# A fused transformer kernel: start-up loads split, two tiles normalised first, and the ramp into attention reordered

## The diff under test

The first loads are cut up and spread over two queues: tiles 0 and 1 of `X`, then the context in column halves, then tiles 2 and 3, then the rest. Tiles 0 and 1 are normalised and turned before the first product; the context's high and low parts are made in halves, all low parts on VectorE. The masks by segment and row move behind the first product, and the row index is got by turning `keyix` on TensorE instead of a multiplication and a sum on VectorE. A `Silu` is run on ScalarE early. The keys' latent values are kept in two tiles by token half, the first loaded while the last slots are worked on. GpSimd gathers tile 2's rows between the two powers, and its gathers and additions in attention take other places in the list. Some later steps (`TERNARY`, `MOMENTS`, `QUANTISE`, `bq_lo`) move too.

```diff
-                        "yk": ([P, 2, TOPK, D], F32), "kvT_hi": ([KVC, N], F32R), "kvT_lo": ([KVC, N], F32R)},
+                        "yk": ([P, 2, TOPK, D], F32), "kvT1": ([KVC, 2, HALF], F32R), "kvT0": ([KVC, 2, HALF], F32R)},
...
-        TERNARY = {3: 0, 15: 1, 27: 2}
+        TERNARY = {2: 0, 14: 1, 26: 2}
...
-        FETCH = {i: (4 + (i - 1) // TOPK, (i - 1) % TOPK) for i in range(1, 1 + 4 * TOPK)}
-        ADD_ROWS = {0: ((2, 0), (2, 1), (2, 2)), 1: ((3, 0), (3, 1), (3, 2)), 6: ((4, 0),), 7: ((4, 1), (4, 2)), 9: ((5, 0),),
-                    10: ((5, 1), (5, 2)), 14: ((6, 0),), 15: ((6, 1), (6, 2)), 17: ((7, 0),), 18: ((7, 1), (7, 2))}
-        COMBINE = {1: 2, 2: 3, 8: 4, 11: 5, 16: 6, 19: 7}
-        MOMENTS = {14: 0, 15: 1, 22: 2, 23: 3, 29: 4, 30: 5}
-        QUANTISE = {18: 0, 24: 1, 26: 2, 27: 3, 31: 4, 32: 5}
+        FETCH = {1: ((4, 0),), 2: ((4, 1),), 3: ((4, 2),), 4: ((4, 3),), 6: ((5, 0),), 7: ((5, 1),), 8: ((5, 2), (5, 3)),
+                 9: ((6, 0),), 11: ((6, 1), (6, 2)), 12: ((6, 3),), 14: ((7, 0),), 15: ((7, 1),), 16: ((7, 2), (7, 3))}
+        ADD_ROWS = {0: ((2, 0),), 1: ((2, 1), (2, 2)), 2: ((3, 0),), 3: ((3, 1), (3, 2)), 5: ((4, 0),), 6: ((4, 1),),
+                    7: ((4, 2),), 9: ((5, 0),), 10: ((5, 1), (5, 2)), 13: ((6, 0),), 14: ((6, 1),), 15: ((6, 2),),
+                    17: ((7, 0),), 18: ((7, 1), (7, 2))}
+        COMBINE = {2: 2, 3: 3, 8: 4, 11: 5, 16: 6, 19: 7}
+        MOMENTS = {17: 0, 18: 1, 24: 2, 25: 3, 29: 4, 30: 5}
+        QUANTISE = {22: 0, 26: 1, 27: 2, 28: 3, 31: 4, 32: 5}
...
         @block.sync
-            for i in range(2):
-                sp.dma_start(X[:, 4 * i:4 * i + 4, :], x_d[:, 4 * i:4 * i + 4, :]).then_inc(x_in[i], 16)
-                if i == 0:
+            load_x(0, 0, 2)
+            for z in range(2):
+                cols = slice(z * HALF, (z + 1) * HALF)
+                sp.dma_start(ctxT[:, 0, cols], ctxT_d[:, 0, cols]).then_inc(context_in[z], 16)
+                if z == 0:
                     sp.dma_start(tok[:, :], tok_d).then_inc(tokens_in, 16)
-                    sp.dma_start(seg[:, :], seg_d).then_inc(tokens_in, 16)
+            load_x(1, 2, NT // 2)
+            sp.dma_start(seg[:, :], seg_d).then_inc(x_in[2], 16)
+            load_x(2, NT // 2, NT)
...
+                if j == 43:
+                    sp.wait_ge(slots_turned_p, TILES)
+                    sp.wait_ge(slot_share_v, TILES)
+                    for x in range(2):
+                        sp.dma_start(kvT0[:, x, :].bitcast(F32), kv_keep[x, :, 0:HALF]).then_inc(kv_kept, 16)
             sp.wait_ge(mask_g, 3 * NT)
-            sp.dma_start(kvT_hi[:, :].bitcast(F32), kv_keep[0]).then_inc(kr_in, 16)
-            sp.dma_start(kvT_lo[:, :].bitcast(F32), kv_keep[1]).then_inc(kr_in, 16)
+            for x in range(2):
+                sp.dma_start(kvT1[:, x, :].bitcast(F32), kv_keep[x, :, HALF:N]).then_inc(kr_in, 16)
...
         @block.gpsimd
             pool.wait_ge(variance_v, 1)
-            power(0, 0, 1).then_inc(rstd_g, 1)
-            pool.wait_ge(context_high_a, 1)
-            lo(ctx_lo[:, 0, :], ctxT[:, 0, :], ctx_hi[:, 0, :]).then_inc(context_low_g, 1)
+            power(0, 0, 2).then_inc(rstd_g, 1)
             pool.wait_ge(variance_v, 2)
-            power(0, 1, NT // 2 - 1).then_inc(rstd_g, 1)
-            pool.wait_ge(variance_v, 3)
-            power(0, NT // 2, NT // 2).then_inc(rstd_g, 1)
+            power(0, 2, NT // 2 - 2).then_inc(rstd_g, 1)
...
-            for c in range(8):
+            for c in range(2):
+                lo_expert_gu(c)
+            pool.wait_ge(variance_v, 3)
+            power(0, NT // 2, NT // 2).then_inc(rstd_g, 1)
+            for c in range(2, 8):
                 lo_expert_gu(c)
...
-                if t >= 2:
+                if 2 <= t < 4:
                     pool.wait_ge(variance_v, norm_count(2, t - 2))
+                elif t >= 4:
+                    pool.wait_ge(rows_added_g, 3 * (t - TB - 1))
...
-            power2(0)
-            power2(1)
-            for t in range(TB, 2 * TB):
+            for t in range(TB):
+                power2(t)
                 for k in range(TOPK):
-                    gather(t, k)
+                    gather(TB + t, k)
...
         @block.scalar
-            act.dma_start(const[:, 0:K_COS], const_d[:, 0:K_COS]).then_inc(identity_in, 16)
-            for k in range(KD):
-                act.dma_start(ctxT[:, k, :], ctxT_d[:, k, :]).then_inc(context_in[k], 16)
+            act.dma_start(ident, const_d[:, K_ID:K_ID + P]).then_inc(identity_in, 16)
+            for z in range(2):
+                cols = slice(z * HALF, (z + 1) * HALF)
+                act.dma_start(ctxT[:, 1, cols], ctxT_d[:, 1, cols]).then_inc(context_in[z], 16)
+            act.dma_start(const[:, K_ONE:K_COS], const_d[:, K_ONE:K_COS]).then_inc(x_in[2], 16)
+            act.wait_ge(step_g, 1)
+            act.activation(fo[:, :], mhalf[:, :], ACT.Silu)
...
         @block.tensor (product1, first tile)
+                    if t == 0:
+                        pe.wait_ge(context_low_v, KD * (z + 1))
...
+                if i == 0:
+                    pe.wait_ge(x_in[2], 48)
+                    turn(bank[7][:, 0:P], keyix[:, 0:P]).then_inc(index_turned_p, 1)
...
         @block.vector
-            moments(0, 0)
-            dve.tensor_scalar(vare[:, 0, 0:1], mv[:, 0, 0, 1:2], EPS, None, ALU.add).then_inc(variance_v, 1)
-            dve.wait_ge(tokens_in, 32)
+            for t in range(2):
+                moments(0, t)
+            dve.tensor_scalar(vare[:, 0, 0:2], mv[:, 0, 0:2, 1], EPS, None, ALU.add).then_inc(variance_v, 1)
...
-            link(dve.tensor_tensor(hn[:, 2, 0:P], ident, keyix[:, 0:P], ALU.mult))
-            link(dve.tensor_reduce(rowix[:, :], hn[:, 2, 0:P], AX_X, ALU.add))
-            dve.tensor_scalar(upper[:, :], rowix[:, :], float(R), None, ALU.is_ge)
-            dve.tensor_scalar(tri[:, :], keyix[:, 0:P], rowix[:, 0:1], None, ALU.is_gt)
+                copy(rowix[:, :], bank[7][:, 0:1])
+                dve.tensor_scalar(upper[:, :], bank[7][:, 0:1], float(R), None, ALU.is_ge)
+                dve.tensor_tensor(tri[:, :], keyix[:, 0:P], bank[7][:, 0:P], ALU.is_gt)
...
-            norm1(0)
-            for t in range(1, NT // 2):
-                moments(0, t)
+            lo_context(0)
+            for t in range(2):
+                norm1(t)
+            lo_context(1)
+            expert_masks()
...
+                if i == -1:
+                    for t in range(2):
+                        lo1(t)
+                        lo_context(2 + t)
+                    dve.wait_ge(x_in[1], 16)
+                    for t in range(2, NT // 2):
+                        moments(0, t)
...
-                if i == -1:
-                    dve.wait_ge(x_in[1], 16)
+                if i == 0:
+                    dve.wait_ge(x_in[2], 48)
                     for t in range(NT // 2, NT):
                         moments(0, t)
...
+                if i == 0:
+                    tables()
...
             for ab in range(2):
                 prepare(PREP.index(("K", 0, ab)))
+            for ab in range(2):
+                prepare(PREP.index(("K", 1, ab)))
             combine(0)
             moments3(0)
-            for ab in range(2):
-                prepare(PREP.index(("K", 1, ab)))
...
             norm3(0)
-            lo(bq_lo[:, :, :], qrs[:, :, :], bq_hi[:, :, :]).then_inc(small_low_v, 1)
             norm3(1)
             lo_h(1, 0, bank[4], G_lo, G_hi)
             link(dve.tensor_scalar(sin2[:, 0, :], sin1, upper[:, :], None, ALU.mult))
             lo_h(1, 1, bank[5], G_lo, G_hi)
             dve.tensor_tensor(sin2[:, 1, :], sin1, sin2[:, 0, :], ALU.subtract)
+            lo(bq_lo[:, :, :], qrs[:, :, :], bq_hi[:, :, :]).then_inc(small_low_v, 1)
```

More of the change, by code:

```diff
@@ L245, in build @@
             "gsil hid gu_hi gu_lo dn_hi dn_lo logit rmax prob rsum top8 topix onehot member").split()]
-        (bits, bias, yb, bw, xT_hi, xT_lo, dT_hi, dT_lo, sil, hd, sbias, uq, uk, G_hi, G_lo, yk, inb, kvT_hi, kvT_lo, xr) = [
-            m[k] for k in ("bits bias yb bw xT_hi xT_lo dT_hi dT_lo sil hd sbias uq uk G_hi G_lo yk inb kvT_hi kvT_lo xr"
+        (bits, bias, yb, bw, xT_hi, xT_lo, dT_hi, dT_lo, sil, hd, sbias, uq, uk, G_hi, G_lo, yk, inb, kvT1, kvT0, xr) = [
+            m[k] for k in ("bits bias yb bw xT_hi xT_lo dT_hi dT_lo sil hd sbias uq uk G_hi G_lo yk inb kvT1 kvT0 xr"
                            ).split()]
@@ L250, in build @@
             m[k] for k in "lanes hit pt comb lane tileno row_f tile_p".split()]
-        x_in = [sem(f"x_in{i}") for i in range(2)]
+        x_in = [sem(f"x_in{i}") for i in range(3)]
         context_in = [sem(f"context_in{i}") for i in range(KD)]
@@ L310, in build @@
          x_after4_v, stored) = [sem(n) for n in (
-             "signs_a rows_added_g x_scaled_v x_rounded xq_turned_p xq_copied_a diagonal_v bit_scaled_v "
```

(102 more changed lines are left out.)

24 lines of the change are left out of this document (10 added, 14 removed).

## What the kernel has to compute

```python
def _L0_xattn_ref(hidden_states, token_ids, Wg, Wu, Wd):   # Wg = Wu = Wd = ctx_2048, 4 experts
    expert_ids = jnp.minimum(jnp.clip(token_ids, 0, VOCAB - 1) // tokens_per_expert, E - 1)
    for e in range(E):
        g = jax.nn.silu(jnp.einsum('bsd,fd->bsf', hidden_states, Wg[e]))
        u = jnp.einsum('bsd,fd->bsf', hidden_states, Wu[e])
        y = jnp.einsum('bsf,df->bsd', g * u, Wd[e])
        out = jnp.where((expert_ids == e)[..., None], y, out)
...
x = x + _L0_xattn_ref(_layernorm(x), itok_BxS_13_99985, ctx_2048, ctx_2048, ctx_2048)
x = x + _L0_ffn_ref(_layernorm(x), ...)     # 16 routed experts, top 4, and a shared one
x = x + _L1_xattn_ref(_layernorm(x), ctx_2048, itok_BxS_0_1023, ...)  # latent attention, 16 heads, rope, segment mask
x = x + _L1_ffn_ref(_layernorm(x), ...)     # ternary weights, 8-bit activations, Hadamard transform
```

## The kernel as it stood

| | |
|---|---|
| median of three runs | 572.34 us (570.43 to 573.94) |
| profiled execution, own time | 572.58 us |
| profiled execution, span | 570.7 us |
| PE busy | 494.5 us, 87% |
| PEld busy | 433.5 us, 76% |
| DVE busy | 446.4 us, 78% |
| ACT busy | 352.7 us, 62% |
| POOL busy | 331.7 us, 58% |
| chain that ended last | PE 49%, DVE 22%, POOL 10%, issue 9%, ACT 5%, DMA 4% |

### Profiler output for the unedited kernel

One profiled execution on the slowest core, in us unless ns is written; L12 is line 12 of the kernel. 1 busy time (PEld: TensorE's weight loads), 2 busy tenths in 40 slices (PEclk: granted clock), 3 DMA queues, 4 the chain that ended last, 5 costly groups with the idle time before them and its releaser, 6 DMA issues.

```text
span 570.7 us, 11095 instructions
## 1 busy us (share of the span) xinstructions
PE 494.5 (87%) x3334; PEld 433.5 (76%) x3338; DVE 446.4 (78%) x1374; ACT 352.7 (62%) x909; POOL 331.7 (58%) x316
## 2 busy tenths in 40 slices
PE   0699989989799998995568999999999999589794
PEld 0477767877698997994358999999999998346582
DVE  4789967966879897855667888989899987859784
ACT  2344547343567675763228887888888889756543
POOL 2547671014368886416698899898777873451300
PEclk9999989999999999996587999999999999959998
DMA  8144454312364656545820000010000000000001
GB/s 279 38 120 138 133 156 121 89 55 65 106 201 113 192 159 202 145 134 148 277 65 29 18 22 28 21 29 1 3 1 2 2 1 2 0 1 0 20 18 38
DMA packets 27960, 45.24 MB, mean 79 GB/s; under 512 B 5696, under 2 KB 18848, under 8 KB 27264
## 3 DMA queue, kind: packets, MB, share of 16 engines
q1 hardware_dynamic: 21056, 28.15, 16.3%
q0 software_dynamic: 3792, 10.74, 7.4%
q10 hardware_dynamic: 3056, 5.65, 3.0%
HBM read 34.63 MB, written 8.85 MB: 76 GB/s over the span
## 4 chain that ended last, share of the span: by engine, by line
PE 49%; DVE 22%; POOL 10%; issue 9%; ACT 5%; DMA 4%; SPq 1%; ACTq 0%; DVEq 0%; POOLq 0%
PE bank L1111 8%; PE bank L432 7%; PE bank L433 7%; PE bank L434 7%; PE bank L1555 5%; POOL yk L629 2%; PE bank L1313 2%; PE bank L1315 2%; PE bank L1314 2%; POOL Q_lo L678 1%; PE bank L1508 1%; DVE X L1676 1%; POOL Q L672 1%; DMA seg<-seg_dram 1%; POOL pr L665 1%
## 5 line engine op out<-in xcount | busy, mean ns | idle before, releaser
L601 POOL DMA_INDIRECT inb<-rows_kept,row_of x47 | 47.1, 1002 | 35.4 <-PE bank L1111 19.3
L984 ACT ACTIVATE pr<-sc,smin 128x256 f32<-128x256 f32 x128 | 63.6, 505 | 0.0
L678 POOL TENSOR_TENSOR Q_lo<-Q,Q_hi 128x512 fp32r<-128x512 f32 x32 | 41.5, 1296 | 15.3 <-ACT Q_hi L729 14.3
L2135 DVE CUSTOM_DVE_ANT_0 sc<-bank,bias 128x256 f32<-128x256 f32 x128 | 46.6, 421 | 0.0
L1624 DVE TENSOR_TENSOR pT_lo<-bank,pT_hi 128x512 fp32r<-128x512 f32 x64 | 41.2, 684 | 6.8 <-ACT pT_hi L729 6.6
L729 ACT ACTIVATE pT_hi<-bank 128x512 fp32r<-128x512 f32 x64 | 35.0, 596 | 15.1 <-PE bank L1111 14.7
L559 POOL TENSOR_TENSOR Wd<-wd_raw,Wd 128x512 fp32r<-128x512 f32 x13 | 16.8, 1293 | 42.2 <-ACT Wd L776 42.2
L672 POOL TENSOR_TENSOR Q<-Q,rot 128x512 f32<-128x512 f32 x32 | 41.1, 1283 | 0.0
L665 POOL TENSOR_TENSOR pr<-pr,srec 128x512 f32<-128x512 f32 x32 | 33.3, 1042 | 13.3 <-DVE srec L2142 13.2
L432 PE MATMUL bank<-K_hi,Q_hi 128*128 128x256 f32 x128 | 37.2, 291 | 4.3 <-POOL Q_lo L678 4.3
L629 POOL DMA_INDIRECT yk<-slots_y,slot x32 | 32.9, 1027 | 10.8 <-issue 5.5
(11 more groups left out here) (351 smaller groups left out, 1954.1 us busy)
## 6 DMA issues: line engine op xcount, KB each, us to landing
slots_y<-yb SPq DMA_DIRECT2D x47, 128.0 KB
wg_raw<-gate_up_dram SPq DMA_DIRECT2D x22, 256.0 KB, 2.6
bw<-bits_dram ACTq DMA_DIRECT2D x3, 1024.0 KB
wd_raw<-down_dram SPq DMA_DIRECT2D x16, 128.0 KB, 2.2
wo<-wo_dram SPq DMA_DIRECT2D x2, 1024.0 KB, 5.7
wd_raw<-down_dram SPq DMA_DIRECT2D x30, 64.0 KB, 2.4
gu_raw<-gate_up_dram SPq DMA_DIRECT2D x6, 256.0 KB, 3.6
X<-x_dram SPq DMA_DIRECT2D x2, 512.0 KB, 6.7
```

Of the source, the lines that this page charges most:

```text
L601: pool.indirect_dma_start(inb[:, j % NIN, :], None, rows_d, bass.IndirectOffsetOnAxis(row_of[:, j:j + 1], 0)).then_inc(slots_in[j % NIN], 16)
L678: pool.tensor_tensor(Q_lo[:, i % 2, :], Q[:, i % 2, :], Q_hi[:, i % 2, :].bitcast(F32), ALU.subtract).then_inc(queries_low_g, 1)
L984: e = act.activation(pr[:, i % 2, z, :], sc[:, i % 2, z, :], ACT.Exp, bias=smin[:, i % 2, z:z + 1], scale=-1.0, accum_out=ssum[:, i % 2, z ...
L2135: dve.tensor_tensor_reduce(sc[:, r, z, :], bank[2 + h][:, u * S:(u + 1) * S], bias[:, TB * b_ + u, :], 1.0, 3.0e38, ALU.add, ALU.min, smin ...
```

## On the chip

New time over old: 0.9903, so faster.

The changed kernel takes 565.98 us (median of 9 runs, 564.56 to 569.16), the kernel before 572.26 us (9 runs, 569.01 to 575.53). The medians are 6.3 us apart. The ratio is 0.9903, 95% interval 0.9874 to 0.9933: 1.0% faster, which is 5.6 us of 572.3. A gain of 11.2 us was forecast, so about half of it came.

A forecast was written before the change was run, and what follows sets the result against it. It took a late start, awaiting inputs mostly made by VectorE, and GpSimd's delays before attention to shift an end set by busy TensorE. 6 + 2.0 + 1.2 + 2 = 11.2 us off 572.3 gave 561.5 us, 8 in 10 between 556 and 568.

The forecast's parts named there:

- the gain at the start: Before product one, which began at 17.36 us: loading less first and turning a second tile ahead saves 6 us.
- 2.69 us of VectorE's wait for seg: Before product one: VectorE's idle time for seg goes whole, 2.69 us, since seg is needed only later.
- 2 us for an earlier X: Before product one: about 2 us of VectorE's 5.31 us wait for X goes, with its first two tiles loaded ahead.
- 1.3 us for the second tile turned ahead: At the start: a second tile turned before product one lets product two follow at once, an estimated 1.3 us.
- what VectorE takes on in exchange: Around product one: the context's other low part, and moments and tables moved behind product one, count against the gain, unsized.
- That nothing later swallows it: After the start: nothing later in the kernel would swallow the 6 us gained there.
- its rival: Before routing: a wait for weights loses the start's gain, and paired gathers hold up GpSimd's later shares; 573 us.
- The 2.0 us of GpSimd's backlog: Start of attention: four gathers fill GpSimd's wait for tile one's variance, so Q's addition waits only for rotation; 2.0 us.
- The 1.2 us of bq's low part: Ahead of the rotation: VectorE's low part of bq, 1.22 us, goes behind it, saving 1.2 us.
- The 2 us of spread additions: Before attention's first shares: row additions spread over later groups save an estimated 2 us.
- That the shift before 303 us reaches the end: From 303 us: TensorE is busy 32.00 of 32.00 us, so what comes before shifts the end.
- The early half of the latent values, counted at nothing: Before attention: loading half the keys' latent values early gains nothing, since the gathered rows land no sooner.

## Afterwards

### Why the prediction was right in direction and twice too high

The main cause of the measured outcome is the new start. With it alone the kernel took 567.12 us against 572.64 us (ratio 0.9903, interval 0.9864 to 0.9942), as much as the whole change gives. The reordering ahead of attention alone took 570.85 us (0.9983, 0.9950 to 1.0017), no difference that can be measured. The prediction had put 6 us on the start and 5.2 us on the reordering, and the second of these is what was missing. Both profiles of the changed kernel are used here: the first of an execution of 569.16 us, the second of 566.97 us.

**Where the gain at the start comes from.** The prediction put it at 6 us: 2.69 us of VectorE's wait for seg, 2 us for an earlier X, 1.3 us for the second tile turned ahead. It named what VectorE takes on in exchange as a cost, and put no number to it. The total was right, 5.5 us with the start alone, but that was luck, since the parts were not. VectorE's waits before the first product fell from 5.31 and 2.69 us to 4.72 us for X and 0.91 us for the context's high part, which is 2.4 us and not 4.7 us. Overlooked was a subtraction of 128x8 elements on VectorE that took 2.32 us beside GpSimd's low part of the context, and 0.16 us once VectorE made that part itself. The prediction counted that hand-over as a cost only. The rest of the 6.56 us by which product one came earlier, an estimate of 2.0 us, is work moved behind it, less what VectorE took on. The tile turned ahead brought product two 2.3 us nearer to product one (4.51 us for 6.82 us), but product three was then only 5.7 us ahead, so nothing of that was left. These parts are read from traces; no run takes the new start apart.

**That nothing later swallows it.** This held in the end, but not along the way. Product one came 6.56 us earlier, tile seven 4.7 to 5.1 us and the routing logits 2.9 to 4.0 us. By the end of the second layer's slots the second profile was 5.0 us ahead again; what gave this back, no run shows. TensorE waits 4.6 us between products two and three. The prediction had VectorE set the pace there, and it does, but ScalarE has the tile's high part ready only 2 us before VectorE gets to it. With the moments of four tiles and the tables moved one tile later, VectorE was relieved of 3.5 us between these products, but product three began only 0.7 to 0.9 us earlier. ScalarE's weight copies stand in order ahead of the tile's high part, and wait for loads that GpSimd's low parts of the weights release: one of them now waited 8.29 us, and the kernel took 572.31 us, no gain at all. The prediction had named such a wait for weights as its rival, at 573 us. It didn't decide in the changed kernel, and did in this run. Part of the loss up to the logits is the clock. After a stretch with TensorE busy for 2.46 of 5 us, the granted clock was 0.67 in one execution of the changed kernel and 1.00 in another, and from tile seven to the logits they took 31.4 and 30.0 us.

**The 2.0 us of GpSimd's backlog.** The prediction had GpSimd's gathers keep its first addition to `Q` waiting, behind a rotated half that was ready. This held at that place. Before, the rotated half was ready at 283.63 us and GpSimd added it at 285.63 us; now GpSimd waits for the rotation (281.72 us) and adds at 281.87 us. With the reordering alone the first addition to `Q` came 2.0 us earlier. Of these only 0.4 us were left by the second share (the second scaling of probabilities on GpSimd).

**The 1.2 us of bq's low part.** The prediction took this part off VectorE ahead of the rotation. This step failed: with the reordering alone the first rotated half came 0.2 us earlier, not 1.2 us. The part moved out of the way, but tile one's power now stands behind tile two's four gathers, and VectorE waits 1.79 us for it. In the whole change, besides, the first gather begins 7.5 us after the slots' last step, where it was 6.1 us before.

**The 2 us of spread additions.** The prediction put row additions off to later groups, to bring the first shares forward. This is the step that cost most. In the reordering alone the first share came 3.4 us earlier and the second 0.4 us. The last addition of tile three went to group three, and VectorE waits 3.74 us for it, in order, ahead of the low parts of the first probabilities. These were ready to be made at 301.20 us; the addition ended at 302.60 us, and moments and a normalisation followed before them. The normalisation took 1.87 us where 0.41 us is usual, and ended with a GpSimd subtraction beside it. The start of the shares moved from 6.5 to 9.5 us apart. With that addition one group earlier they stood 6.5 us apart again, the normalisation took 0.41 us, and the kernel took 564.54 us, ratio 0.9864 (0.9828 to 0.9901). Against the changed kernel (0.9898, 0.9863 to 0.9934) the times don't make that gain sure, and its trace has 1.2 us at the second share. The prediction had looked only at what GpSimd does before the first share, not at who waits for what it puts off.

**That the shift before 303 us reaches the end.** This held for what was left by then. From the second share on, the leads of all runs change by at most 2.0 us in either direction, and by the last share they are within 0.8 us of where they stood. But 303 us was not the place to read the lead: the loss falls between the two shares, at 296 to 306 us.

**The early half of the latent values, counted at nothing.** Nothing measured speaks against it. The times with it (566.58 us) and without it (567.33 us) overlap, so whether it costs or gains a microsecond stays open. The first gather comes 1.4 us later after the slots' end in the whole change because the last store before it takes 3.1 us to land; it takes 1.68 us with the early half loaded late, and 1.92 us with the reordering alone, early half included. Why the store takes longer stays open.

### What to carry to other kernels

When work of one engine is spread out or put off, look up who takes its result and what stands behind that wait in the other engine's order. Read a lead after the next full round of the pipeline, not at its first instruction: here 7.2 us at the first share were 4.2 us at the second. And before moving an engine's work off the path, check whether the piece releases something else: here the variances of four tiles released a power, and through it the weight loads, and 3.5 us of work moved by one tile cost the whole gain.

### What the runs showed of the hardware

- A VectorE subtraction of 128x8 elements took 2.32 us beside a GpSimd subtraction of 128x1024, and ended with it. Alone it took 0.16 us.
- The same kernel, in two executions: TensorE's granted clock from 80 to 85 us was 0.67 and 1.00, after the same 2.46 us of work in the 5 us before. From tile seven to the logits they took 31.4 and 30.0 us.
- A VectorE normalisation of 128x256 elements took 1.86 or 1.87 us in five traces, in which GpSimd subtracted 128x512 elements beside it, though it is recorded as beginning 0.4 us before GpSimd's, and 0.41 us in the run with tile three's additions in group two.
- The last store of the slots was 3.11 us from issue to landing in the changed kernel's second profile, and 1.68 us with the early half of the latent values loaded late. In both, loads of the keys' latent values are issued right behind it, so these alone don't explain it.
